# Score matmuls of two attentions put on 64-row and 32-row tiles of TensorE

## The edit

In the first attention, for all units but the first, the product with the low part of the key takes only the high part of the query, a contraction of 64 rows instead of 128. The high query part lies in one half of the rows of one tensor and in the other half of a second tensor, filled by a fifth copy, and matmuls that follow each other use alternate halves. The first product of block 2 is issued ahead of the second of block 3. In the second attention the score matmuls for the exponentials contract over the head's own 32 rows, and, in all groups but the first, the two matmuls of a step belong to two heads. Small moves: the last normalisation goes from GpSimd to VectorE, the inversion of the sums ahead of another VectorE operation, the bias is added batch by batch at other places, and a few VectorE steps change places.

```diff
             at1.vector_maxima(dve, range(4, 6))
             ffn.vector_multiply(dve, 0, 1)
+            ffn.vector_multiply(dve, 0, 2)
+            at0.y_low(dve, at0.last)
             at1.vector_maxima(dve, range(6, at1.AHEAD))
-            at0.y_low(dve, at0.last)
-            ffn.vector_multiply(dve, 0, 2)
             at1.vector(dve)
...
+                if g < 2 * UNITS - 1:
+                    at0.normalise(pool, g)
...
+    elif g == 24:
+        w.wait_constants(pool)
+        at1.add_bias(pool, 0, range(0, 2))
+    elif g == 25:
+        at1.add_bias(pool, 0, range(2, NB))
     elif g == 26:
-        w.wait_constants(pool)
...
-    MOVES = 4
+    MOVES = 5
...
+        self.query_again = sb("query_again", [P, SEQ], F16)
+        self.rows = [(slice(0, DQ), slice(DQ, P)), (slice(DQ, P), slice(0, DQ))]
...
-        else:
-
-            pe.wait_ge(self.moved[j], 16 * self.MOVES * u)
-            products = [(self.query[j], self.key[j][:, n]) for n in range(2)]
-        for k, blocks in enumerate(self.SHARE):
-
-            wait(pe, self.exp_done, 3 * (g - 1) + k + 1)
-            for i in blocks:
-                for n, (query, key) in enumerate(products):
-                    mm = pe.matmul(self.place[i], query[:, i * P:(i + 1) * P], key[:, 0:(i + 1) * P],
-                                   start=n == 0, stop=n == len(products) - 1)
-            mm.then_inc(self.s_ready, 1)
+            for k, blocks in enumerate(self.SHARE):
+
+                wait(pe, self.exp_done, 3 * (g - 1) + k + 1)
+                for i in blocks:
+                    for n, (query, key) in enumerate(products):
+                        mm = pe.matmul(self.place[i], query[:, i * P:(i + 1) * P], key[:, 0:(i + 1) * P],
+                                       start=n == 0, stop=n == len(products) - 1)
+                mm.then_inc(self.s_ready[k], 1)
+            return
+        pe.wait_ge(self.moved[j], 16 * self.MOVES * u)
+        first, again = self.rows[j]
+        pe.wait_ge(self.exp_done, 3 * (g - 1) + 1)
+        self.key_high(pe, j, 3)
+        pe.wait_ge(self.exp_done, 3 * (g - 1) + 2)
+        self.key_high(pe, j, 2)
+        self.key_low(pe, j, 3, self.query[j], first).then_inc(self.s_ready[0], 1)
+        self.key_low(pe, j, 2, self.query_again, again)
+        self.key_high(pe, j, 0)
+        pe.wait_ge(self.exp_done, 3 * (g - 1) + 3)
+        self.key_high(pe, j, 1)
+        self.key_low(pe, j, 0, self.query_again, again).then_inc(self.s_ready[1], 1)
+        self.key_low(pe, j, 1, self.query[j], first).then_inc(self.s_ready[2], 1)
+
+    def key_high(self, pe, j, i):
+
+        pe.matmul(self.place[i], self.query[j][:, i * P:(i + 1) * P], self.key[j][:, 0, 0:(i + 1) * P],
+                  start=True, stop=False)
+
+    def key_low(self, pe, j, i, query, rows):
+
+        return pe.matmul(self.place[i], query[rows, i * P:(i + 1) * P], self.key[j][rows, 1, 0:(i + 1) * P],
+                         start=False, stop=True)
...
-        pe.wait_ge(self.prob_ready, g + 1)
+        if g == 2 * UNITS - 1:
+            pe.wait_ge(self.last_prob_ready, 1)
+        else:
+            pe.wait_ge(self.prob_ready, g + 1)
...
-    def normalise(self, pool, g):
+    def normalise(self, eng, g):
         j = g % 2
-        pool.wait_ge(self.sums_inverted, g + 1)
+        eng.wait_ge(self.sums_inverted, g + 1)
         for i in range(NB):
             prob = self.prob[j][i][:, :]
-            op = pool.tensor_scalar(prob, prob, self.inv_total[j][:, i:i + 1], 1.0, ALU.mult, ALU.mult)
-        op.then_inc(self.prob_ready, 1)
+            op = eng.tensor_scalar(prob, prob, self.inv_total[j][:, i:i + 1], 1.0, ALU.mult, ALU.mult)
+        op.then_inc(self.last_prob_ready if g == 2 * UNITS - 1 else self.prob_ready, 1)
 
     def y_low(self, dve, unit):
         dve.wait_ge(self.y_hi_done, unit.number + 1)
...
+            self.invert(dve, unit, 1)
+            if unit.number == UNITS - 1:
+                self.normalise(dve, 2 * UNITS - 1)
             if exists(unit - 1):
                 self.y_low(dve, unit - 1)
-            self.invert(dve, unit, 1)
...
             sp.wait_ge(self.lo_done, 2 * u + j - 1)
 
-            wait(sp, self.s_ready, 3 * (2 * u + j - 1))
+            for ready in self.s_ready:
+                wait(sp, ready, 2 * u + j - 1)
             q, k = self.halves[j][0:DQ, :, :], self.halves[j][DQ:P, :, :]
-            for n in range(2):
-                rows = slice(n * DQ, (n + 1) * DQ)
-                sp.dma_start(self.query[j][rows, :], q[:, n, :]).then_inc(self.moved[j], 16)
+            first, again = self.rows[j]
+            sp.dma_start(self.query_again[again, :], q[:, 0, :]).then_inc(self.moved[j], 16)
+            sp.dma_start(self.query[j][first, :], q[:, 0, :]).then_inc(self.moved[j], 16)
+            sp.dma_start(self.query[j][again, :], q[:, 1, :]).then_inc(self.moved[j], 16)
+            for rows in self.rows[j]:
                 sp.dma_start(self.key[j][rows, :, :], k).then_inc(self.moved[j], 16)
...
-    STEPS0 = {(0, 1): (0, 1, 2), (0, 3): (3, 4, 5), (1, 0): (6, 7, 8), (1, 3): (9, 10, 11), (2, 0): (12, 13)}
+    STEPS0 = {(0, 2): (0, 1, 2), (0, 3): (3, 4, 5), (1, 0): (6, 7, 8), (1, 3): (9, 10, 11), (2, 0): (12, 13)}
...
-    DOWN, NORM, NORM_FROM, NORM_AFTER_EACH = (0, 1), (0, 2), 22, 2
+    DOWN, NORM, NORM_FROM, NORM_AFTER_EACH = (0, 1), (0, 2), 22, 1
...
+    def blocks(self, group, s, half):
+
+        if group == 0:
+            return [(s, 2 * half + n) for n in range(2)]
+        return [(s // 2 * 2 + n, s % 2 * 2 + half) for n in range(2)]
...
-        for n in range(2):
-            key = 2 * half + n
-            mm = pe.matmul(self.s_bank[half][:, n * SEQ:(n + 1) * SEQ], self.c.keys[:, s, 1, key * P:(key + 1) * P],
-                           self.qmT[group % 2][:, :], start=True, stop=True)
+        for n, (head, key) in enumerate(self.blocks(group, s, half)):
+            rows = slice(head * STRIP, (head + 1) * STRIP)
+            mm = pe.matmul(self.s_bank[half][:, n * SEQ:(n + 1) * SEQ], self.c.keys[rows, head, 1, key * P:(key + 1) * P],
+                           self.qmT[group % 2][rows, :], start=True, stop=True)
         mm.then_inc(self.scored, 1)
 
...
-        wait(act, self.scored, 2 * GH * group + GH if pair else 2 * GH * (group - 1))
+        wait(act, self.scored, 2 * GH * (group - 1))
...
         act.wait_ge(self.scored, 2 * GH * group + 2 * s + half + 1)
-        act.activation(self.probT[group % 2][:, s, 2 * half:2 * half + 2, :].rearrange("p k t -> p (k t)"),
-                       self.s_bank[half], ACT.Exp, scale=ROT_SCALE).then_inc(self.exp_done, 1)
+        (head, key), (last, _) = self.blocks(group, s, half)
+        probT = self.probT[group % 2]
+        out = probT[:, head, key:key + 2, :] if head == last else probT[:, head:last + 1, key, :]
+        act.activation(out, self.s_bank[half].rearrange("p (n t) -> p n t", n=2), ACT.Exp, scale=ROT_SCALE
+                       ).then_inc(self.exp_done, 1)
 
...
-        dve.wait_ge(self.bias_added, 1)
+        dve.wait_ge(self.bias_added, b + 1)
...
+    def add_bias(self, pool, b, tiles):
+
+        c = self.c
+        pool.wait_ge(c.norm1.normed_ready, NB * (b + 1))
+        for t in tiles:
+            x = c.x[:, b * NB + t, :]
+            op = pool.tensor_tensor(x, x, c.bo[:, :], ALU.add)
+        if tiles.stop == NB:
+            op.then_inc(self.bias_added, 1)
...
-        pool.wait_ge(c.norm1.normed_ready, NT)
-        pool.tensor_tensor(c.x[:, :, :], c.x[:, :, :],
-                           c.bo[:, :].rearrange("p (a d) -> p a d", a=1).broadcast_to([P, NT, D]), ALU.add
-                           ).then_inc(self.bias_added, 1)
...
+            self.add_bias(pool, b, range(NB))
```

More of the change, by code:

```diff
@@ L305, in _ @@
             for g in range(2 * UNITS):
-                at0.normalise(pool, g)
+                if g < 2 * UNITS - 1:
+                    at0.normalise(pool, g)
                 gpsimd_behind(pool, c, g)
@@ L757, in __init__ @@
                       1: s_bank[2][:, 0:2 * P]}
-        self.qk_ready, self.val_ready, self.s_ready, self.pT_ready, self.y_ready, self.z_ready = map(
-            sem, ("qk_ready", "val_ready", "s_ready", "pT_ready", "y_ready", "z_ready"))
+        self.qk_ready, self.val_ready, self.pT_ready, self.y_ready, self.z_ready = map(
+            sem, ("qk_ready", "val_ready", "pT_ready", "y_ready", "z_ready"))
+        self.s_ready = [sem(f"s_ready{k}") for k in range(len(self.SHARE))]
         self.hi_done, self.exp_done, self.pT_copied, self.val_copied, self.y_hi_done = map(
@@ L763, in __init__ @@
             sem, ("max_done", "lo_done", "sums_inverted", "prob_ready", "y_lo_done", "z_added"))
+        self.last_prob_ready = sem("last_prob_ready")
         self.first_ready, self.first_hi, self.first_lo = map(sem, ("first_ready", "first_hi", "first_lo"))
@@ L1023, in maxima @@
         for k, blocks in enumerate(self.SHARE):
-            dve.wait_ge(self.s_ready, 3 * g + k + 1)
```

(1 more changed line is left out.)

## The program it belongs to

```python
def _L0_attn_ref(x, Q, K, V, W):          # causal, 16 heads, d_query = d_value = 64
    q = jnp.einsum('qdh,bcd->bhcq', Q, x) * sq
    k = jnp.einsum('qdh,bcd->bhcq', K, x) * sq
    v = jnp.einsum('vdh,bcd->bhcv', V, x) * sv
    att = jnp.einsum('bhcq,bhCq->bhcC', q, k) / d_query
    att = jnp.where(causal, att, -jnp.inf)
    p = jax.nn.softmax(att, axis=-1)
    y = jnp.einsum('bhcC,bhCv->bhcv', p, v)
    return jnp.einsum('dvh,bhcv->bcd', W, y) * (math.sqrt(d_embed / d_value) / num_heads)
...
def _L1_attn_ref(x, Wq, Wv, Wo, bo):      # 16 heads of 8, keys are a rotation table
    q = q * cos[None, None] + _rotate_half(q) * sin[None, None]
    k_pos = cos + _rotate_half(jnp.ones((T, Dh), dtype=x.dtype)) * sin
    sim = jnp.einsum('bhid,jd->bhij', q, k_pos) * scale
    attn = jax.nn.softmax(sim, axis=-1)
    out = jnp.einsum('bhij,bhjd->bhid', attn, v)
    return out @ Wo.T + bo
...
# x is (16, 512, 128), float32
xn = _layernorm(x, axis=-1)
x = x + _L0_attn_ref(xn, ...) + _L0_ffn_ref(xn, ...)      # gated, 384 hidden
xn = _layernorm(x, axis=-1)
x = x + _L1_attn_ref(xn, ...) + _L1_ffn_ref(xn, ...)      # 8 experts, top 2
```

## Where the time went without the edit

| what | value |
|---|---|
| time, median of 3 runs | 389.52 us (388.27 to 389.57) |
| time of the profiled execution | 388.47 us |
| its span, slowest core | 386.5 us (cores 383.1 to 386.5) |
| TensorE busy | 359.0 us (93%) |
| ScalarE busy | 280.6 us (73%) |
| VectorE busy | 262.9 us (68%) |
| GpSimd busy | 208.2 us (54%) |
| TensorE's share of the chain that ended last | 71% |

### One profiled run, no edit

The page is one execution under the profiler, slowest core; times in us unless marked ns, Lnnn a source line. Parts: engine busy times, 40 slices in busy tenths (PEclk is TensorE's granted clock), DMA queues, the critical chain, the costliest instruction groups (busy, mean ns, idle before and its releaser), DMA issues.

```text
span 386.5 us, 8353 instructions; the slowest of 8 cores (383.1 to 386.5 us)
## 1 busy us (share of the span) xinstructions
PE 359.0 (93%) x2872; PEld 204.3 (53%) x2872; DVE 262.9 (68%) x732; ACT 280.6 (73%) x638; POOL 208.2 (54%) x313
## 2 busy tenths in 40 slices
PE   7979999999999999997887799999999899999995
PEld 7546666565676667665453142333334226666663
DVE  4787665576676766662789678878887415666666
ACT  1679999998987998998556466776775766556562
POOL 5588889888996673995731637010000004655551
PEclk9999999999999999999999899999999999999999
DMA  5646555543443433330000000000000000000000
GB/s 134 201 106 148 135 136 138 125 98 105 101 108 92 107 79 70 83 81 3 0 2 0 2 0 2 1 0 2 3 0 2 1 2 0 3 2 28 2 2 27
DMA packets 15257, 20.56 MB, mean 53 GB/s; under 512 B 2800, under 2 KB 9200, under 8 KB 15216
## 3 DMA queue, kind: packets, MB, share of 16 engines
q1 hardware_dynamic: 15072, 19.78, 21.3%
q10 hardware_dynamic: 144, 0.26, 0.2%
HBM read 7.71 MB, written 0.52 MB: 21 GB/s over the span
## 4 chain that ended last, share of the span: by engine, by line
PE 71%; DVE 14%; ACT 11%; issue 3%; POOL 1%; DVEq 0%; ACTq 0%; POOLq 0%
PE psum L1126 12%; PE psum L864 9%; PE psum L852 7%; PE psum L1677 7%; PE psum L1651 6%; PE psum L1137 5%; DVE at_neg_max L1865 5%; PE psum L1664 5%; PE psum L836 5%; PE psum L802 3%; ACT at_probT L954 3%; ACT at_prob L943 3%; PE psum L816 2%; DVE psum L1027 2%; PE psum L168 2%
## 5 line engine op out<-in xcount | busy, mean ns | idle before, releaser
L1865 DVE TENSOR_REDUCE at_neg_max<-psum 128x1 f32<-128x512 f32 x128 | 83.5, 685 | 18.9 <-PE psum L1651 18.6
L1041 POOL TENSOR_SCALAR at_prob<-at_prob,at_inv_total 128x128 f32<-128x128 f32 (+3 forms) x128 | 65.7, 531 | 32.9 <-DVE at_inv_total L1034 32.9
L1816 ACT ACTIVATE at_probT<-psum 128x1024 f32<-128x1024 f32 x64 | 62.6, 1022 | 25.7 <-PE psum L1664 25.5
L1027 DVE CUSTOM_DVE_ANT_0 psum<-psum,causal 128x512 f32<-128x512 f32 (+3 forms) x128 | 59.0, 523 | 31.2 <-PE psum L836 31.2
L943 ACT ACTIVATE at_prob<-psum,at_neg_max 128x512 f32<-128x512 f32 (+3 forms) x128 | 67.0, 550 | 11.2 <-DVE at_neg_max L1027 11.2
L1193 POOL TENSOR_TENSOR hidden_lo<-product,hidden_hi 128x512 f16<-128x512 f32 x33 | 37.6, 1158 | 39.1 <-ACT hidden_hi L1182 38.8
L1651 PE MATMUL psum<-keys,qT 128*128 128x512 f16 x128 | 45.3, 387 | 7.4 <-DVE at_neg_max L1865 6.5
L954 ACT ACTIVATE at_probT<-psum 128x512 f32<-128x512 f32 (+3 forms) x128 | 45.7, 454 | 1.1 <-PE psum L852 0.6
L852 PE MATMUL psum<-ident,at_prob 128*128 128x128 f32 x320 | 41.3, 276 | 2.8 <-POOL at_prob L1041 2.8
L1664 PE MATMUL psum<-at_qmT,keys 128*128 128x512 f16 x128 | 38.4, 385 | 4.4 <-ACT at_qmT L1783 2.8
L836 PE MATMUL psum<-at_key,at_query 128*128 128x128 f16 (+7 forms) x256 | 40.9, 299 | 0.3 <-ACT at_prob L943 0.2
(11 more groups left out here) (244 smaller groups left out, 786.4 us busy)
## 6 DMA issues: line engine op xcount, KB each, us to landing
at_key<-at_halves SPq DMA_DIRECT2D x60, 128.0 KB, 2.4
at_query<-at_halves SPq DMA_DIRECT2D x60, 64.0 KB, 2.0
loaded_moe<-in_moe SPq DMA_DIRECT2D x4, 512.0 KB, 4.4
loaded_moe_down<-in_moe_down SPq DMA_DIRECT2D x2, 512.0 KB, 4.2
keys<-in_keys SPq DMA_DIRECT2D x4, 256.0 KB, 3.2
loaded_qk<-in_qk SPq DMA_DIRECT2D x3, 256.0 KB, 9.5
loaded_v<-in_v SPq DMA_DIRECT2D x1, 512.0 KB, 3.7
loaded_w<-in_w SPq DMA_DIRECT2D x1, 512.0 KB, 9.4
```

Source lines behind the costliest of these rows:

```text
L1027: op = dve.tensor_tensor_reduce(out=self.place[i], in0=self.place[i], in1=mask, scale=-1.0, scalar=-MASKED, op0=ALU.add, op1=ALU.min, accu ...
L1041: op = pool.tensor_scalar(prob, prob, self.inv_total[j][:, i:i + 1], 1.0, ALU.mult, ALU.mult)
L1816: act.activation(self.probT[group % 2][:, s, 2 * half:2 * half + 2, :].rearrange("p k t -> p (k t)"), self.s_bank[half], ACT.Exp, scale=RO ...
L1865: dve.tensor_reduce(self.neg_max[group % 2][:, t, s:s + 1], self.max_bank[n % 2], AX_X, ALU.max, negate=True).then_inc(self.max_done, 1)
```

## Forecast, written ahead of the run

The prediction took TensorE to bound both stretches the change acts on. Savings of 9 us in the second attention, 3.5 in the first and 1.5 between them made 14 us off 389.5, so 376 us, range 370 to 383.5.

## Measured

Change in run time: +2.3%.

The change took 397.79 us (396.05 to 400.28) and the kernel before 389.54 us: 1.0234 times as long, 95% interval 1.019 to 1.0278. The forecast was 376 us, with 0.04 for slower. In the profiled execution the cores span 388.1 to 394.4 us; before they spanned 383.1 to 386.5. Times are compared between executions in which neither die as a whole ran at a lower clock.

A forecast was written before the change was run, and what follows sets the result against it.

The forecast's parts named there:

- 9 us in the second attention: Second attention: 56 overlapping pairs save 12.0 us in all; about two thirds counted while maxima last, nearly all later: 9 us.
- 3.5 in the first: First attention: 3.5 us counted on out of 6.4 us, given ScalarE busy 35.73 of 40 us and later first scores.
- Strips overlap: Both attentions: neighbouring score matmuls on different row strips and banks overlap, as those in different column strips do now.
- A pair saves 0.215 us of TensorE: Second attention: a pair takes 0.60 us, one matmul alone 0.385, so overlap saves 0.215 us; the first attention likewise.
- TensorE bounds the first attention, since it is busy 39.35 of 40 us: First attention: TensorE, busy 39.35 of 40 us, sets the limit.
- The later first scores cost 0.16 us a head: First attention: the first block's scores come some 384 columns, 0.16 us, later, behind another block's first matmul.
- The gain of 6.4 us: First attention: 512 of 2,560 columns a head run beside others, saving 0.215 us for 30 heads, 6.4 us.
- The prediction's own way to a loss, 394 us: Row strips do not overlap, nothing is saved, later first scores cost 30 x 0.16 = 4.8 us; slower had 0.04.
- The fifth copy per head lands in time: First attention: the added fifth copy per head should land in time; no cost was given.
- The small moves: Between the attentions: GpSimd's last four normalisations, 2.06 us on the chain, go to VectorE; with reordered small work 1.5 us.

## Looking back

### Why the prediction was wrong

The prediction gave 376 us, 14 us less, from 9 us in the second attention, 3.5 in the first and 1.5 between them. The kernel took 397.79 us instead of 389.54.

**The main causes of the measured outcome are two.** The first is the new order of the score products in the first attention: it delays the first maximum of each head, VectorE's masked maximum over the largest block of scores. The second is TensorE's clock, which the narrow matmuls of the second attention brought down on single cores. Taking the parts back one after another shows their sizes. With the second attention's score matmuls on all 128 rows again, the kernel took 392.09 us, 5.7 us less, and no core of the profiled execution had a stretch at 1.2 GHz between 195 and 235 us, while with the strips three cores had, for up to 13.7 us. With the 64-row products of the first attention on 128 rows as well it took 390.92 us, 1.2 us less. With the old order of the products too it took 388.38 us, 2.5 us less, and a core at full clock 385.3 instead of 387.9.

- **Strips overlap: right.** Two matmuls on different rows start together, and 128 of them fill 27.0 us instead of 38.4.
- **A pair saves 0.215 us of TensorE: this step failed.** It left out what a change of row shape costs, 0.10 us before each matmul whose row shape differs from the one before. In the first attention a head's score block has four such changes and took 1.28 us instead of 1.09, so where 0.215 us a head were to be saved, 0.19 us were lost. In the second attention, from one maxima matmul to the next with a pair between them it was 0.65 us and is 0.64. The Trainium skill, TensorEngine Tiling (Array Packing), section Key Properties, says that changing the tiling mode drains TensorE; by that rule a lone pair between full-height matmuls pays on its way in and on its way out. The trace agrees, with 0.10 us at each. The second attention gained 1.0 us at full clock (87.47 to 86.51), not 9. Where two pairs stand together TensorE does gain 0.43 us, but the four exponentials of that place take ScalarE 3.8 to 3.9 us in both kernels; that they are what holds the pace there is read from the rows, and no run tested it.
- **TensorE bounds the first attention, since it is busy 39.35 of 40 us: this step failed.** Between the scores of a unit's two heads the chain goes from the scores of the largest block through VectorE's maxima and low halves back to the next projection. Three orders and both row shapes gave the same law: the second head's scores come 3.16 us after the first maximum starts (3.79, 3.96, 4.06 and 4.17 us from scores to scores with first maxima at 0.63, 0.80, 0.90 and 1.01). One kernel halved the changes of shape and cut a head's score block from 1.28 to 1.08 us of TensorE, and its first attention took 1.0 us longer than the change's, not less, since its first maximum started later. The other interval, from the second head to the next unit, was the same in all these kernels from the third unit to the 15th, 6.06 us where it is shortest.
- **The later first scores cost 0.16 us a head: named, but taken as a loss against a gain.** The delay is 0.17 us from the order, as expected, plus 0.10 us from the change of shape ahead of the low product, and it lengthened one interval of each unit, not two: 13 units at 0.27 us and the last one at 0.20 make 3.7 us of the 4.6 us that the stage grew by. The gain of 6.4 us that it was set against did not exist. The prediction's own way to a loss, 394 us, had this delay on all 30 heads and rested on strips that do not overlap, which they do; that it came nearer the measured time is luck.
- **The fifth copy per head lands in time: nearly right.** It holds nothing back in a steady unit, but early on, behind the loads of other layers, the queue of copies is on the chain, and one interval grew from 6.16 to 6.99 us, 0.8 us once. The copy's issue is 0.5 us of that chain; no run left the copy out, so its own share is not shown.
- **The small moves (the last normalisation on VectorE, reordered small work) give 1.5 us: right in sign for their stage, too large.** The last normalisation takes 1.27 us on VectorE instead of 2.06. The stage between the attentions is 49.18 us before and 48.72 with all scores back to 128 rows and the old order: 0.5 us. That kernel, with the small moves and the fifth copy left, took 388.38 us, 0.2% less than before (ratio 0.9967 to 0.9989). Its full-clock cores were longer, 384.4 to 386.3 us against 382.7 to 384.4, so the 0.2% is not less work; the slowest cores, which set the time, lost less to the clock.
- **The clock: the sum had no term for it.** Before, in 200 to 215 us, TensorE was busy 11.92 of 15 us, and only one core of eight had a half-clock stretch about there, of 3.4 us. With the change core 1 was busy 11.75 us there and had a granted clock of 0.69 over the next 15 us. With the second attention back on 128 rows core 1 was busy 11.53 us, less, and kept the full clock. In the first of the eight groups no strip runs beside another; with that group alone back on 128 rows the kernel took 392.66 us, and its stretches were 3.4 us at most in the profiled execution. The long drops thus go with the narrow, unpaired matmuls, not with idle time. By what rule the chip decides was not tried.

The effects do not add up: putting the first attention's 64-row products back on 128 rows alone gives 3.9 us, the second attention's strips alone 5.7, both together 6.9. Of the 3.9 only 1.8 us show on a core at full clock (388.1 to 386.3). The rest is not work; it is put down here to the clock of the slowest core, which differs from execution to execution: the four of the change took 396.05 to 400.28 us.

### What to carry to other kernels

Count the changes of tile shape before counting the overlaps: a packed pair between full-height matmuls pays 0.10 us on each side here, as much as it saves at 512 columns, so pack only where several packed matmuls can stand in a row. Before shortening TensorE's work, look at which engine its next block waits for, and keep the matmul that frees the longest chain first; 98% busy (39.35 of 40 us) did not make TensorE the limit. After any change that narrows the matmuls, read the granted clock of every core, since the slowest one is the metric.

### What the runs showed of the hardware that was not expected

- TensorE's busy share counts a matmul's whole pass (0.38 us for one of 512 columns) and not the 0.215 us after which the next can start. A stretch full of single matmuls looks busier than it is: shortening a head's score block by 0.2 us left the second interval of a unit at 6.06 us.
- Narrow matmuls lowered the clock of single cores while TensorE was as busy as before: in the profiled execution 10 to 14 us at 1.2 GHz on two of eight cores, none there in the same kernel with the second attention on 128 rows. In the other three executions of the change six or seven cores had a mean granted clock below 0.988, which no core had in four executions with 128 rows. On core 1 of the change the span was 394.4 us, against 388.1 us on core 6, which kept the full clock.
